# The last stage of a two-layer recurrent kernel: where the mixer's output tiles go, and a result stored in three parts

### Which function is being tuned?

```python
for l in range(DEPTH):                       # DEPTH = 2, the layers of _L1_ffn_ref
    ...
    x = x + o @ wo
    h = shift_token(x)
    h = layernorm(h) * lg + lb               # written out in the reference
    h = h @ w1 + b1
    a, g = jnp.split(h, 2, axis=-1)
    h = a * jax.nn.gelu(g, approximate=False)
    x = x + h @ w2 + b2                      # what this ends with is the gate's input
...
z = z.reshape(*z.shape[:-2], N_HEADS * D_HEAD)
return z @ W_o.T + b_o                       # the mixer, _L1_attn_ref
...
xn = _layernorm(x, axis=-1)
s = _L1_attn_ref(xn, ...)
g = _silu(_L1_ffn_ref(xn, ...))
x = x + s * g                                # the result
```

### What was edited?

The mixer's four output tiles of sequence 1 are no longer computed together ahead of the later feed-forward. Tile 0 is computed before its up projection, tile 1 between up and down projection, tiles 2 and 3 after the down projection. Tiles 0 to 2 are written to bank 2 and tile 3 to bank 3, and TensorE no longer waits for VectorE to take them. VectorE adds gate times bias to x, then multiplies the gate with the product straight from PSUM, in two parts (tiles 0 to 2, tile 3), and adds x to each part. The result of sequence 1 is stored in two parts, which with sequence 0 makes three stores. The helper `mixer_output` gets the bank and the tiles that signal as arguments; its other caller keeps the defaults.

```diff
@@ -1055,15 +1055,15 @@
     e.activation(m["zT"][:, p % NHP, :], m["bank"][:, KEY_BANK, :], ACT.Copy).then_inc(f["f_z_ready"], 1)
 
 
-def mixer_output(e, m, f, s, tiles=range(NT)):
+def mixer_output(e, m, f, s, tiles=range(NT), bank=KEY_BANK, signal=(NT - 1,)):
 
     e.wait_ge(f["f_z_ready"], NHP * (s + 1))
     for n in tiles:
         for hp in range(NHP):
-            ins = e.matmul(m["bank"][:, KEY_BANK, n * P:(n + 1) * P], m["zT"][:, hp, n * P:(n + 1) * P], m["woT1"][:, hp, :],
+            ins = e.matmul(m["bank"][:, bank, n * P:(n + 1) * P], m["zT"][:, hp, n * P:(n + 1) * P], m["woT1"][:, hp, :],
                            start=(hp == 0), stop=(hp == NHP - 1))
-    if tiles[-1] == NT - 1:
-        ins.then_inc(f["f_out_done"], 1)
+        if n in signal:
+            ins.then_inc(f["f_out_done"], 1)
 
 
 def take_mixer(e, m, f, s):
@@ -1857,24 +1857,20 @@
 
 def feed_forward(nc, block, m, f, z, l):
 
-    seqs = range(NB)
-
-    def result(e, link, s):
-        e.wait_ge(z["gate_ready"], s + 1)
-        e.wait_ge(f["f_out_ready"], l + 1)
-        hn = rows_of(m, "hn", s)
-        link(e.tensor_tensor(hn, hn, rows_of(m, "s1", s), ALU.mult))
-        e.tensor_tensor(hn, hn, rows_of(m, "x", s), ALU.add).then_inc(z[f"out{s}_ready"], 1)
+    MIXER_BANK = 2
+    FIRST_TILES, LAST_TILE = slice(0, NT - 1), slice(NT - 1, NT)
 
     @block.tensor
     def _(e):
         first_feed_forward(e, m, z, l)
-        mixer_output(e, m, f, l)
+        mixer_output(e, m, f, l, range(0, 1), MIXER_BANK, ())
         e.wait_ge(z["hnT_low"], LATER + 1)
-        e.wait_ge(f["f_out_ready"], l + 1)
         for part in range(NFB):
             up_part(e, m, z, LATER, part)
+        mixer_output(e, m, f, l, range(1, 2), MIXER_BANK, ())
         down(e, m, z, l, LATER)
+        mixer_output(e, m, f, l, range(2, NT - 1), MIXER_BANK, (NT - 2,))
+        mixer_output(e, m, f, l, range(NT - 1, NT), MIXER_BANK + 1)
 
     @block.scalar
     def _(e):
@@ -1886,36 +1882,55 @@
         for part in range(NFB):
             gelu_part(e, m, z, l, LATER, part)
         load_table(e, m, ACT.Silu)
-        for s in seqs:
+        for s in range(NB):
             e.wait_ge(z["ff_ready"], s + 1)
             e.activation(rows_of(m, "hn", s), rows_of(m, "xc", s), ACT.Silu).then_inc(z["gate_ready"], 1)
 
     @block.gpsimd
     def _(e):
+        link = chained(e, z["result_chain"])
         e.wait_ge(z["var_ready"], LATER + 1)
         rsqrt(e, m, m["r1"][:, LATER * NT:TT]).then_inc(z["rstd_ready"], 1)
         e.wait_ge(z["hnT_low"], LATER + 1)
         added_bias(e, m, l, LATER).then_inc(z["bias_added"], 1)
-        result(e, chained(e, z["result_chain"]), 0)
+        e.wait_ge(z["gate_ready"], 1)
+        hn = rows_of(m, "hn", 0)
+        link(e.tensor_tensor(hn, hn, rows_of(m, "s1", 0), ALU.mult))
+        e.tensor_tensor(hn, hn, rows_of(m, "x", 0), ALU.add).then_inc(z["out0_ready"], 1)
 
     @block.vector
     def _(e):
         link = chained(e, z["ff_chain"])
+        gate, x, product_of = rows_of(m, "hn", LATER), rows_of(m, "x", LATER), rows_of(m, "s1", LATER)
+
+        def result(tiles, done):
+
+            e.wait_ge(f["f_out_done"], l + done)
+            link(e.tensor_tensor(product_of[:, tiles, :], gate[:, tiles, :],
+                                 m["bank"][:, MIXER_BANK - 1 + done, :].rearrange("p (n d) -> p n d", n=NT)[:, tiles, :], ALU.mult))
+            e.tensor_tensor(product_of[:, tiles, :], product_of[:, tiles, :], x[:, tiles, :], ALU.add).then_inc(z["out1_ready"], 1)
+
         later_norms(e, m, z, link, l)
         fed_forward(e, m, z, 0)
         row_parts(e, m, z, LATER)
-        take_mixer(e, m, f, l)
         for part in range(NFB):
             product(e, m, z, l, LATER, part)
         fed_forward(e, m, z, LATER)
-        result(e, link, LATER)
+        e.wait_ge(z["gate_ready"], LATER + 1)
+        link(e.tensor_tensor(product_of, gate, m["bo1"][:].unsqueeze(1).broadcast_to((P, NT, D)), ALU.mult))
+        link(e.tensor_tensor(x, x, product_of, ALU.add))
+        result(FIRST_TILES, 1)
+        result(LAST_TILE, 2)
 
     @block.sync
     def _(e):
-        for s in seqs:
-            e.wait_ge(z[f"out{s}_ready"], 1)
-            e.dma_start(m["out_d"][s].rearrange("(n p) d -> p n d", p=P), rows_of(m, "hn", s)).then_inc(m["out_stored"], 16)
-        e.wait_ge(m["out_stored"], 16 * NB)
+        rows = [m["out_d"][s].rearrange("(n p) d -> p n d", p=P) for s in range(NB)]
+        e.wait_ge(z["out0_ready"], 1)
+        e.dma_start(rows[0], rows_of(m, "hn", 0)).then_inc(m["out_stored"], 16)
+        for done, tiles in enumerate((FIRST_TILES, LAST_TILE)):
+            e.wait_ge(z["out1_ready"], done + 1)
+            e.dma_start(rows[LATER][:, tiles, :], rows_of(m, "s1", LATER)[:, tiles, :]).then_inc(m["out_stored"], 16)
+        e.wait_ge(m["out_stored"], 16 * (NB + 1))
```

### What did one profiled run look like?

One profiled execution on the slowest core, in us unless ns is written; L12 is line 12 of the kernel. 1 busy time (PEld: TensorE's weight loads), 2 busy tenths in 40 slices (PEclk: granted clock), 3 DMA queues, 4 the chain that ended last, 5 costly groups with the idle time before them and its releaser, 6 DMA issues.

```text
span 596.7 us, 12389 instructions; the slowest of 8 cores (592.2 to 596.7 us)
## 1 busy us (share of the span) xinstructions
PE 526.2 (88%) x4784; PEld 420.5 (70%) x4784; DVE 474.0 (79%) x875; ACT 353.0 (59%) x838; POOL 233.3 (39%) x159
## 2 busy tenths in 40 slices
PE   7859999999828979589999989888889999989894
PEld 6749999999725668356766666667656777666684
DVE  4899999999979787978888876566888888866243
ACT  3717876766532454467767766653667678756423
POOL 2404384342208443555454430414355555501111
PEclk8878999999965895979999999998999999989899
DMA  7494100000002000100000002000000000000001
GB/s 208 107 314 123 64 2 21 1 1 2 2 2 87 3 1 0 28 20 19 20 19 12 9 20 80 2 1 9 19 20 20 20 19 19 20 1 1 1 1 35
DMA packets 13387, 20.16 MB, mean 34 GB/s; under 512 B 3081, under 2 KB 8594, under 8 KB 13330
## 3 DMA queue, kind: packets, MB, share of 16 engines
q1 hardware_dynamic: 13330, 19.38, 11.5%
HBM read 13.81 MB, written 0.52 MB: 24 GB/s over the span
## 4 chain that ended last, share of the span: by engine, by line
PE 42%; DVE 12%; ACT 9%; issue 6%; POOL 1%; POOLq 0%; ACTq 0%; DVEq 0%
PE bank L1303 6%; PE bank L1045 5%; PE bank L720 4%; ACT early L1453 4%; PE bank L1063 2%; PE bank L1692 2%; PE bank L1700 2%; PE bank L1333 2%; PE bank L1287 2%; PE bank L1375 2%; PE bank L1306 2%; DVE nmax L1575 2%; PE bank L1352 2%; PE bank L712 1%; PE bank L869 1%
## 5 line engine op out<-in xcount | busy, mean ns | idle before, releaser
L1453 ACT ACTIVATE early<-bank,nmax 128x512 f32<-128x512 f32 (+3 forms) x128 | 66.1, 525 | 82.3 <-PE bank L1045 43.8
L745 POOL TENSOR_TENSOR work<-work,sint 128x512 f32<-128x512 f32 x28 | 36.4, 1318 | 94.0 <-ACT work L730 91.6
L608 PE MATMUL bank<-w,turned 128*128 128x128 f32 x576 | 71.9, 279 | 0.0
L1575 DVE TENSOR_REDUCE nmax<-bank 128x2 f32<-128x1024 f32 (+1 forms) x64 | 51.2, 821 | 24.9 <-PE bank L1306 24.5
L461 ACT ACTIVATE turned<-bank,b 128x256 f32<-128x256 f32 x144 | 56.5, 477 | 22.9 <-PE bank L595 22.9
L608 PEld LDWEIGHTS bank<-w,turned 128*128 128x128 f32 x576 | 68.9, 195 | 1.1 <-ACT turned L461 0.8
L113 POOL TENSOR_TENSOR nrm<-nrm,minus_half 128x16 f32<-128x16 f32 x16 | 58.8, 3675 | 3.7 <-DVE nrm L754 2.4
L554 POOL TENSOR_TENSOR acc<-acc,ys 128x256 f32<-128x256 f32 x32 | 26.4, 824 | 56.7 <-ACT ys L471 56.4
L1537 POOL TENSOR_TENSOR early<-v,rsum 128x512 f32<-128x512 f32 x16 | 27.2, 1700 | 54.0 <-DVE rsum L1582 54.0
L595 PE MATMUL bank<-xH,w1H 128*128 128x256 f32 x144 | 44.0, 306 | 0.6 <-POOL w1L L105 0.6
L1045 PE MATMUL bank<-early 128*64 128x512 f32 (+3 forms) x256 | 41.5, 445 | 0.2 <-DVE kL L106 0.2
(11 more groups left out here) (275 smaller groups left out, 1495.6 us busy)
## 6 DMA issues: line engine op xcount, KB each, us to landing
v2s<-v SPq DMA_DIRECT2D x30, 130.0 KB, 2.3
w_raw<-in_w SPq DMA_DIRECT2D x3, 768.0 KB, 6.8
w<-in_w SPq DMA_DIRECT2D x3, 768.0 KB, 7.2
early<-early SPq DMA_DIRECT2D x8, 128.0 KB, 2.8
wqkv_raw<-in_wqkv SPq DMA_DIRECT2D x1, 768.0 KB, 5.2
turned<-in_wqkv SPq DMA_DIRECT2D x1, 768.0 KB, 5.5
x<-in_x SPq DMA_DIRECT2D x2, 256.0 KB, 3.8
woT<-in_woT SPq DMA_DIRECT2D x1, 512.0 KB, 8.0
```

What stands on the lines that cost most here:

```text
L608: ins = e.matmul(m["bank"][:, 4 + i % 2, n * P:(n + 1) * P], m["hact"][:, i % 2, f, n * P:(n + 1) * P], m["w2"][:, x, f, :], start=(f == 0 ...
L745: return e.tensor_tensor(o[:, :, :, a:a + half], r[:, :, :, half - a:2 * half - a], m["sint"][:, l, :, t % NT, a:a + half].unsqueeze(2).br ...
L1453: ins = e.activation(m["p1"][:, h, KOFF[k]:KOFF[k] + KLEN[k]], m["bank"][:, FS + h, AT[k]:AT[k] + KLEN[k]], ACT.Exp, bias=m["nmax"][:, p % ...
L1575: ins = e.tensor_reduce(m["nmax"][:, p % 2, k, :], m["bank"][:, FS:FS + 2, AT[k]:AT[k] + KLEN[k]], AX.X, ALU.max, negate=True)
```

### How fast was the old version?

| | before |
|---|---|
| time, median of 3 runs | 598.95 us (598.52 to 628.84) |
| the profiled execution's own time | 598.51 us |
| its span on the slowest core (core 1) | 596.7 us |
| spans of the 8 cores | 592.2 to 596.7 us |
| TensorE busy | 526.2 us (88%) |
| VectorE busy | 474.0 us (79%) |
| ScalarE busy | 353.0 us (59%) |
| GpSimd busy | 233.3 us (39%) |
| TensorE busy from 574.40 to 582.40 us | 7.14 us, granted clock 1.00 |
| TensorE busy from 582.40 to 589.50 us | 7.02 us, granted clock 1.00 |
| stores of the result, 256 KB each | 2, median 2.3 us from issue to landing |

### Did it help?

The kernel now needs 0.54% less time.

The changed kernel takes 595.32 us (median of 4 runs, 594.79 to 596.09) against 598.52 us for the kernel before, which is 3.20 us less. The ratio of the two is 0.9946 with a 95% interval of [0.9927, 0.9966]. The kernel before ran four times, and the 598.52 us and the ratio leave out its run of 628.84 us, which fell into a slow state of the chip; the median of all four is 598.74 us, 3.42 us above the changed kernel. The profiled execution took 596.09 us, with a span of 594.3 us on its slowest core, core 4.

A forecast was written before the change was run, and what follows sets the result against it. TensorE was taken to bound the last stage. VectorE's last sum 3.1 us earlier and a smaller last store worth about 0.5 us gave 3.6 us off 598.95, so 595.3 us, range 593.8 to 598.0 us.

The forecast's parts named there:

- Tile 0 hides in the wait for hL: Last stage, ahead of up: tile 0, 1.8 us of TensorE work, fits before hL is ready at 576.39 us.
- the gap of 0.86 us ahead of the up projection: TensorE's gap from 581.55 to 582.41 us, in which VectorE takes the mixer's tiles, was to go.
- The 0.4 us that were to stay idle ahead of up: TensorE between tile 0's end and hL at 576.39 us: about 0.4 us were to stay idle.
- The sum: Whole kernel: last sum 3.1 us earlier and last store about 0.5 us shorter, 3.6 us off 598.95.
- The larger gain: Behind down: add, Silu, bias product and x's sum (0.7 + 0.65 + 0.7 + 0.7 us) run beside the last two tiles.
- VectorE's last sum comes at 589.7 us on the old time scale: End of last stage: product and sum of the last tile end about 589.7 us, 3.1 us earlier than 592.80.
- The product of 1.22 us: VectorE's slow product, which ran against GpSimd's sum, was to go, with sequence 0 finished by about 585.5 us.
- The smaller last store: End of the kernel: the last store holds 64 KB instead of 256, worth about 0.5 us.
- TensorE's clock as the way to the other side: Last stage: granted clock halved for half of TensorE's 14.2 us adds 7.1 us, less the 3.6 gain: 602.5 us.

### Why was the prediction right?

The kernel became 3.20 us faster, 598.52 to 595.32 us, or 3.42 us by the median of all runs before (598.74); a gain of 3.6 us and a time of 595.3 us had been forecast. The numbers below are those of the last stage in the traces, from the end of VectorE's last add to x ahead of it to the end of VectorE's last sum; the tail is what follows until the span ends. Together they became 3.39 us shorter. The main cause is the order of TensorE's work: tiles 2 and 3 of the mixer's four no longer stand ahead of the down projection but run behind it, beside VectorE's and ScalarE's work on its result. Of the 4.10 us by which down begins earlier, these two tiles are 3.6 (half of 7.16), and the wait for VectorE that is gone is 0.86, less 0.35 us for a short wait and a slightly longer up projection. Tile 0 covers TensorE's wait for hL, the low part of the up projection's input, as the first quarter of the product did before. With all four tiles put back ahead of the up projection, everything else as changed, the last stage took 27.5 us, against 23.98 us with the change and 26.9 before it.

- *Tile 0 hides in the wait for hL, tiles 2 and 3 no longer stand ahead of down, and the gap of 0.86 us ahead of the up projection goes.* Right. Up began 10.56 us into the stage instead of 16.51, down 16.76 instead of 20.86, within 0.1 us of the forecast. The 0.4 us that were to stay idle ahead of up were mis-sized: by the trace before, tile 0 from 574.39 us, with 1.79 us of work, ends 0.2 us before hL at 576.39. The idle time measured 0.27 us. The sum did not use this number, as it starts up from hL.
- *The larger gain is that add, Silu, bias product and the sum into x run beside tiles 2 and 3.* Right in place and size: of the 3.35 us between TensorE's end and the last sum 0.96 were left (589.91 to 590.87), 0.8 in the forecast. It holds because of the order only: the two added operations cost 1.4 us behind the gate, and TensorE works on tiles 2 and 3 meanwhile. With all tiles ahead TensorE had nothing left to do beside them, they took 1.9 us, and with the result taken in two parts behind them that outweighed the wait that was removed.
- *VectorE's last sum comes at 589.7 us on the old time scale, 3.1 us earlier.* It came 2.92 us earlier: small gaps between VectorE's operations had been left out. TensorE's end had been forecast at 588.9 and was 588.92 on that scale (589.91 us, less the 0.99 us by which the stage began later).
- *The product of 1.22 us was slow because GpSimd ran beside it.* Right. When GpSimd's work on sequence 0 was held back until it ran beside VectorE again, sums that had taken 0.69 and 0.56 us took 1.64 and 0.91 us and the stage 25.27 us. The bias product took 0.69 us in the changed kernel, and 1.22 us with all four tiles ahead of up, where it began during GpSimd's sum. The Trainium skill, "GPSIMD Engine Reference", section "1. Specifications", says that GpSimd's access to SBUF is shared with VectorE and that they contend when VectorE's instruction reads two inputs from SBUF. The trace agrees: only such ones were slowed, though not the bias product where it began 0.05 us ahead of GpSimd's, and the product with an operand in PSUM stayed at 0.56 us.
- *The smaller last store brings 0.5 us.* Right: the tail fell from 3.90 to 3.43 us, and with the result of sequence 1 stored in one piece of 256 KB it was back at 3.9 us or more.
- *TensorE's clock as the way to the other side, 7.1 us.* It stayed at 1.00 through up in the changed kernel. But the forecast named no condition for a fall, and did not see that the change itself bears on it. The sum counted tile 0 in the wait as 1.8 us of work hidden. It also keeps the clock: with all four tiles computed behind the down projection TensorE was idle 2.04 us ahead of up, the granted clock then was 0.50 for 3.41 us within up, and up took 5.99 instead of 4.4 us; with the wait filled by one tile's product that was computed again later, up took 4.38 us at 1.00. Against leaving the place empty, tile 0 there is worth 1.6 us of clock beside its hidden time. This is no part of the 3.4 us gained, since the kernel before had the mixer's tiles in that place too.

The Trainium skill, "TensorE: Matmul & The Clock Gate", section "What's actually happening", has the clock pass either half or all of its pulses, by how busy the array has been of late. The trace agrees on the two levels in this stage, 0.50 and 1.00.

So the terms of the sum held, 3.39 us in the traces against 3.6, with VectorE's gain sized 0.2 us too large. What was missed is the clock: with the wait ahead of up left empty it fell in this very stage, and tile 0 in that place kept it at 1.00.

### What carries over to other kernels?

When a product is needed only at the end, divide it: one piece into a wait of TensorE, the rest beside the work of other engines that follows the last long dependence, and compare their two ends (here TensorE and VectorE came within 0.4 us of each other). Removing a wait is not a gain in itself: with the tiles all ahead of up, 0.85 us of wait was gone and the stage still 0.6 us longer, because of the operations that the removal had put behind the gate. Read a short piece of a long run by its own start and end on every core; here that resolved 0.05 us where times of whole runs did not resolve 5 us.

### What did the hardware show that was not expected?

- The clock's fall came after the pause, not in it. With all four tiles behind down TensorE restarted at full clock after 2.04 us without work, and 0.14 to 1.22 us later the granted clock went to 0.50 for 3.41 us while TensorE was busy without a break. All eight cores show it, with stages that began up to 5.3 us apart (561.25 to 566.57 us), and up took 5.96 to 6.00 us on each, because the whole stretch at 0.50 lay within up wherever it began. Pauses ahead of up of 0.86 us (the kernel before) and 0.27 us (the changed one) had no such effect.
- The same pause does not always cost the clock. Near 408 us of the kernel before TensorE is idle for 2.04 us as well, ahead of an earlier down projection. On six of the eight cores 3.41 us at 0.50 follow, on cores 2 and 6 none. Core 1, and then core 2 after its pause; the columns are the window, its length, busy time and count of TensorE's matmuls and weight loads, VectorE, ScalarE and GpSimd, the granted clock and the DMA:

```profile
409.93:413.34 3.41, 3.41 (x18) 3.41 (x18) 3.38 (x3) 0.00 (x0) 3.01 (x2) 0.50 0.01 1
410.70:416.00 5.30, 5.30 (x44) 5.17 (x45) 5.05 (x4) 0.00 (x0) 3.41 (x2) 1.00 0.07 14
```

- Between VectorE and GpSimd the operation that began first kept its speed: VectorE's product at 0.69 us, begun 0.05 us ahead of GpSimd's. VectorE's sum, begun 0.68 us after GpSimd's product had started, took 1.64 us. It ended 0.54 us after that product (597.83 us), and the sum of three tiles 0.42 us after GpSimd's sum (599.49 us). That reads as if each had waited for GpSimd's operation to end rather than shared with it; no run was made to test it.
- The tail depends on how the last stores follow each other: 3.43 us with 192 KB issued right ahead of 64 KB, and mostly 3.2 us where the 64 KB were issued 1.1 us behind the 192 KB instead of 0.5 us, because TensorE's fourth tile came later. With sequence 0's 256 KB issued 0.5 us ahead of the 192 KB it was 3.9 to 4.0 us.
